# Attention a's levels in 32-row groups of the array, reciprocals between block transposes, attention b's output without a transpose

## The chip, the cores and the metric

One core of one Trainium2 chip runs the whole program. The metric is the device time of one execution in microseconds, and the figure for a kernel is the median of its runs. The engines are named as the profile names them: PE is TensorE, PEld its weight loads, DVE VectorE, ACT ScalarE, POOL GpSimd, SP SyncE.

## What is computed

A batch of 4 rows, each 512 tokens by 128 channels, goes through attention a, a mixture-of-experts network, attention b, and the network again, each added to the row.

```python
# attention a, per head (4 heads of 32): a decayed linear attention
A = w[:, None] * A + k_t[:, None] * v_t[None, :]      # state, token by token
z = w * z + k_t
out_t = (q_t @ A) / sum(q_t * z)                      # q, k = exp(rmsnorm(...))
y = (sigmoid(xg @ Wg.T) * out) @ Wo.T
# attention b, 16 heads: q, k of 16 features, v of 64, scores 1 + s/4 + (s/4)^2/2, causal
y = tril(taylor(q) @ taylor(k).T) @ v
y = y * rsqrt(mean(y * y) + 1e-5) * g
out = y.reshape(tokens, 1024) @ Wo.T
# the network: softmax over 8 experts, the best two, relu(x @ w1 + b1) @ w2 + b2, weighted
```

## The kernel before, in words

**Stages.** The work of one row is cut into named steps: `STEPS_A` for attention a, `STEPS_B` for attention b, `STEPS_F` for the network, `STEPS_M` and `STEPS_N` for the layer norms ahead of a and b, and `STEPS_S` for the setup of constants and weights. `PHASES` pairs the steps of two rows, so that one row's network runs beside another row's attention, and `TURNS` is a written string of digits that says from which list the next step is taken. Every engine walks through the same merged list and does its own part of each step, so the string sets the order on all five engines at once. The slots are `first` (norm and attention a of row 0, with the setup), then twice `a1_f0`, `b0_f1`, `b1_g0` in a loop over pairs of rows, `a0_g1` between the two turns of the loop, and `g1` (a network alone) at the end.

**PSUM.** There are eight banks of 128 x 512. `bank_uses` gives every product a bank and its place in the order of uses; the semaphores filled0 to filled7 and drained0 to drained7 count these. Attention b takes banks 1 to 4 in a ring and bank 0 for what lasts longer.

**Attention a.** Tokens less than four apart are done as lags with products summed over a head's channels by `headsum`. Pairs of tokens further apart, inside a chunk of 128 tokens, are done in five levels, with blocks of 4, 8, 16, 32 and 64 tokens (`LEVELS`). For level i, `a_klev` (POOL, line 536) scales the lower halves of the keys by powers of the decay. `q_times_w` scales the upper halves of the queries and copies them once per head, with zeros for the other three heads (`whead`), which makes 1024 columns: by DVE at line 1118 for levels 0 and 1 (steps a_q0, a_q1), by POOL at line 556 for levels 2 to 4. PE (line 803) multiplies the two, four products per level, with all 128 rows as contraction and 256 columns. DVE (line 1153) copies what the level's mask lets through into `pmat`, with four instructions of 256 columns per level. Levels alternate between banks 0, 1 and banks 2, 3. POOL makes the operands of a level only when PE has finished the level two before, as the buffers are two. The states that pass from chunk to chunk come at lines 813, 1160 and 1163, and a_y (lines 823 and 826) puts all together. The denominators come from `headsum` times 512 columns (line 789), each the same in the 32 rows of a head; `a_rden` (line 1135) takes the reciprocal of all of them.

**Attention b's end.** `b_wo` (line 951) adds eight products, with the weights stationary and 512 token columns moving, so the output stands with channels on the partitions. ACT copies it out (line 717), PE transposes it in four parts (line 739), and DVE adds it to the row (line 1335).

**Matrix products in fp32.** In the trace every product of fp32 operands has two records of PE and two weight loads; products of the split fp32r operands have one.

Of the kernel before, what the change touches and what calls it, by code (L numbers as in the profile page):

```python
# [51 lines left out]
P = 128  # L52
# [30 lines left out]
STEPS_B += ["b_rT3", "b_wo4", "b_wo5", "b_rb6", "b_rb7", "b_wo6", "b_wo7", "b_out", "b_outT"]  # L83


def bank_uses():
# [14 lines left out]
    for s in STEPS_B:  # L101
# [11 lines left out]
        elif s == "b_wo0":  # L113
            b.append(("b_o", 0))
            continue
        elif s[:4] in ("b_ss", "b_rb") or (s[:3] == "b_v" and s[3:].isdigit()) or s == "b_outT":
            new = [s]
        else:
            continue
# [4 lines left out]
    for phase in (a, f, b, m, n_):  # L124
        n = [0] * 8
        for use, bank in phase:
# [15 lines left out]
    "first": "2020220121211331111112311111111112112",  # L142
    "a1_f0": "010111110011100111110010011100010110101101111011110202020",
    "b0_f1": "0010001000000101100110101101001100000110000110000101001000110101100010100000111000001001000020000020"
             "00020000",
    "b1_g0": "1000010001000010101011001101000101000110000111000011010000101100110200010000011010000100100000200000"
             "00000020",
    "a0_g1": "001100111110011110111001000011001101110121111011110102020",
# [3 lines left out]
def in_turns(slot):  # L152
# [13 lines left out]
    "a_att": 1, "a_klev": 5, "a_kst": 1, "a_lagp": 4, "a_nrm": 1, "a_pmat": 1, "a_qlev": 2, "a_qlev_pool": 3,  # L166
# [3 lines left out]
    "f_xhat": 1, "m_mv": 1, "m_rstd": 1, "m_xhat": 1, "n_mv": 1, "n_rstd": 1, "n_xh": 1, "n_xhat": 1, "n_xl": 1, "step_a_dve": 4,  # L170
# [5 lines left out]
def hybrid_block_kernel(nc: bass.Bass, a, out):  # L176
    with ExitStack() as ctx:
# [25 lines left out]
        whead = sb("whead", [P, HA, 64])  # L203
        pairsel = sb("pairsel", [P, 32])
        half, sgn = sb("half", [P, 1]), sb("sgn", [P, 1])
        lmask = sb("lmask", [P, len(LEVELS), 64], U8)
# [47 lines left out]
        qlev = cut(0, 4).rearrange("p (a n) -> p a n", a=2)  # L254
        klev = sb("klev", [P, 2, T])
        qst, kst = cut(23), cut(24)
        kstT = cut(25).rearrange("p (c n) -> p c n", c=CH)
        rden, ysum, gr, att = cut(26), cut(27), cut(28), cut(29)
# [24 lines left out]
        boT = cut(0)  # L283
# [9 lines left out]
        bank = [ctx.enter_context(nc.psum_tensor(f"bank{i}", [P, 512], F32)) for i in range(8)]  # L293
# [78 lines left out]
        def run(k, eng, steps):  # L372


            def slot(items, last):
                for name, x in items:
# [4 lines left out]
                    if name in ("a_out", "b_outT", f"f_moe{E - 1}", "m_xT", "n_xT"):  # L381
                        k.end(name[0])
# [993 lines left out]
```

## Time and profile before

| | |
|---|---|
| time, median of 3 runs | 662.33 us (658.48 to 663.79) |
| time of the profiled execution | 662.73 us |
| its span, first to last instruction | 661.0 us |
| PE busy | 562.4 us, 85% |
| weight loads busy | 405.0 us, 61% |
| DVE busy | 418.2 us, 63% |
| ACT busy | 269.1 us, 41% |
| POOL busy | 233.3 us, 35% |
| mean granted TensorE clock | 0.957 |

The slots take: `first` 0 to 64.5 us, `a1_f0` to 132.2, `b0_f1` to 219.3, `b1_g0` to 306.3, `a0_g1` to 372.2, then again `a1_f0` to 442.8, `b0_f1` to 529.9, `b1_g0` to 616.9, and `g1` to 661.0. The ends of PE records are modelled, and records of neighbouring products overlap, so the distance from one start to the next says more of a product's cost than its length.

### The profile page before, as it was taken

Reading aid. Unit: us, or ns where it says so; the run is one execution under the profiler, and the core shown is the slowest. Engines: PE = TensorE matmul, PEld = TensorE weight load, DVE = VectorE, ACT = ScalarE, POOL = GpSimd, SP = SyncE. Lnnn points to the kernel's source line nnn. Section 1 sums busy time; section 2 is a strip of 40 time slices with the busy share of each in tenths; the row PEclk is TensorE's granted clock in tenths of the full one; section 3 lists DMA queues with packets and bytes.
Section 4 is the critical chain, followed back from the end, with each engine's and each line's share of the span. In section 5 each row is a group of like instructions: output and inputs, shape, how many; then the busy total and the mean of one; then the engine's idle time right before and its main releaser. Section 6 shows DMA issues by size and latency. Waiting matters only on the chain. (4 is left out here: it accounts for less than half of the span.)

```text
span 661.0 us, 11572 instructions
## 1 busy us (share of the span) xinstructions
PE 562.4 (85%) x3696; PEld 405.0 (61%) x3696; DVE 418.2 (63%) x1120; ACT 269.1 (41%) x617; POOL 233.3 (35%) x205
## 2 busy tenths in 40 slices
PE   0684799799999899996699479979999889999596
PEld 0453589567665566663489358956576466665385
DVE  8795687575556754666695659577455674566431
ACT  2400342167661486632323043216755166671142
POOL 5244148400336003444148215920133400335023
PEclk9879799999999999999699789999999999999799
DMA  8000000000000000000000100000000000000000
GB/s 282 9 1 0 1 1 1 1 1 2 1 1 2 0 1 2 1 19 15 1 0 1 40 1 1 0 1 1 1 1 1 1 1 1 1 1 17 3 1 17
DMA packets 6663, 7.28 MB, mean 11 GB/s; under 512 B 696, under 2 KB 5824, under 8 KB 6336
## 3 DMA queue, kind: packets, MB, share of 16 engines
q1 hardware_dynamic: 6592, 6.38, 3.1%
q8 instruction: 38, 0.62, 0.4%
q14 instruction: 33, 0.27, 0.1%
HBM read 5.33 MB, written 1.05 MB: 10 GB/s over the span
## 5 line engine op out<-in xcount | busy, mean ns | idle before, releaser
L870 PE MATMUL bank<-w,big 128*128 128x128 f32 x1024 | 127.3, 277 | 3.0 <-DVE big L1254 2.6
L664 ACT ACTIVATE big<-bank,cols 128x512 f32<-128x512 f32 x128 | 87.4, 698 | 102.3 <-PE bank L746 101.3
L870 PEld LDWEIGHTS bank<-w,big 128*128 128x128 f32 x1024 | 121.0, 192 | 11.6 <-issue 8.1
L580 POOL TENSOR_TENSOR x<-x,big 128x512 f32<-128x512 f32 x32 | 43.7, 1365 | 154.5 <-DVE x L1245 129.2
L580 POOL TENSOR_TENSOR x<-x,part 128x512 f32<-128x512 f32 x28 | 37.6, 1343 | 92.5 <-DVE part L1254 92.3
L744 PE MATMUL bank<-fxh,w1h 128*128 128x512 f32 x128 | 61.0, 476 | 1.1 <-ACT big L664 1.0
L925 PE MATMUL bank<-big 128*64 128x512 f32 (+3 forms) x384 | 57.0, 439 | 0.0
L585 POOL TENSOR_TENSOR rr<-ssv,mhalf 128x16 f32<-128x16 f32 x16 | 46.6, 2910 | 25.3 <-DVE ssv L1314 25.3
L1306 DVE TENSOR_TENSOR big<-bank,vpre 128x512 f32<-128x512 f32 x32 | 22.1, 692 | 49.7 <-PE bank L925 49.4
L746 PE MATMUL bank<-fxh,w1l 128*128 128x512 f32 x128 | 52.0, 406 | 0.0
L745 PE MATMUL bank<-fxl,w1h 128*128 128x512 f32 x128 | 51.9, 406 | 0.0
L697 ACT ACTIVATE big<-bank 128x512 f32<-128x512 f32 (+1 forms) x96 | 45.1, 545 | 12.6 <-PE bank L910 12.6
L925 PEld LDWEIGHTS bank<-big 128*64 128x64 f32 x384 | 25.4, 136 | 33.1 <-issue 28.4
L1254 DVE TENSOR_TENSOR big<-bank,gate 128x512 f32<-128x512 f32 x32 | 21.9, 683 | 36.1 <-PE bank L870 36.1
L706 ACT ACTIVATE big<-big 128x512 f32<-128x512 f32 x32 | 20.2, 630 | 59.8 <-DVE big L1306 56.4
L1299 DVE SCALAR_TENSOR_TENSOR big<-big,causal 128x512 f32<-128x512 f32 x48 | 31.9, 717 | 17.9 <-ACT big L700 17.9
L803 PE MATMUL bank<-big,klev 128*128 128x256 f32 x160 | 38.0, 381 | 4.7 <-issue 3.8
L1254 DVE TENSOR_TENSOR part<-bank,gate 128x512 f32<-128x512 f32 x32 | 22.0, 687 | 28.0 <-PE bank L870 28.0
L910 PE MATMUL bank<-bigr 32*128 32x128 f32 (+3 forms) x512 | 32.7, 350 | 4.9 <-ACT big L697 2.8
L803 PEld LDWEIGHTS bank<-big,klev 128*128 128x128 f32 x160 | 29.3, 190 | 10.0 <-issue 5.5
L1153 DVE COPY_PREDICATED pbuf<-lmask,bank 128x256 f32<-128x256 uint8 x80 | 29.8, 437 | 6.4 <-PE bank L803 2.9
L744 PEld LDWEIGHTS bank<-fxh,w1h 128*128 128x128 f32 x128 | 25.2, 197 | 13.5 <-issue 7.2
(223 smaller groups left out, 1078.0 us busy)
## 6 DMA issues: line engine op xcount, KB each, us to landing
x<-in_x SPq DMA_DIRECT2D x4, 256.0 KB, 3.1
big<-in_w1L SPq DMA_DIRECT2D x1, 1024.0 KB, 7.3
w<-in_w2L SPq DMA_DIRECT2D x1, 1024.0 KB, 9.7
result<-xout SPq DMA_DIRECT2D x4, 256.0 KB, 2.4
big<-in_WbvT SPq DMA_DIRECT2D x1, 512.0 KB
wbo<-in_WboT SPq DMA_DIRECT2D x1, 512.0 KB
xn<-in_x SPq DMA_DIRECT2D x2, 256.0 KB, 9.4
wa_all<-in_WaT SPq DMA_DIRECT2D x1, 320.0 KB, 3.9
```

Source lines behind the costliest of these rows:

```text
L580: pool.tensor_tensor(y[:, :, :], x[:, :, :], part[n % 2], ALU.add).then_inc(k.gives("f_acc"), 1)
L585: pool.tensor_tensor(rr[:, :, :], ssv[:, :, :], mhalf[:, :].rearrange("p (c a) -> p c a", a=2), ALU.pow)\
L664: act.activation(hbuf[:, i % HBUF, :], bank_of(use)[:, :], ACT.Relu, bias=b1c[:, i:i + 1]).then_inc(drained(use), 1)
L697: act.activation(scores(h, r), bank_of(use)[:, 0:T - r * P], ACT.Square, bias=1.0, scale=0.25).then_inc(drained(use), 1)
L744: mm(o, lhs[0], rhs[0], start=start, stop=False)
L745: mm(o, lhs[0], rhs[1], start=False, stop=False)
L746: return mm(o, lhs[1], rhs[0], start=False, stop=stop)
L803: ins = mm(bank_of(use)[:, c % 2 * 256:(c % 2 + 1) * 256], klev[:, i % 2, cs(c)], qlev[:, i % 2, c * 256:(c + 1) * 256], start=True, stop= ...
L870: ins = mm(bank_of(use)[:, cs(c)], hbuf[:, i % HBUF, cs(c)], w2[:, i, :], start=(i == 2 * n), stop=(i > 2 * n))
L910: ins = mm(bank_of(use)[:, at:at + T - j * P], kk[rows, g % 2, cs(j)], q[rows, g % 2, j * P:T], start=not last, stop=bool(last))
L925: ins = mm(bank_of(use)[DB * u:DB * u + DB, j * P:T], vv[:, j, h * DB:(h + 1) * DB], scores(h, j), start=(j == 0), stop=(j == CH - 1))
L1254: tt(part[n % 2], chunks(bank_of(use)[:, :]), gate[:, :, n:n + 1].broadcast_to([P, CH, C]), ALU.mult).then_inc(drained(use), 1)
```

## The change

The levels of attention a are multiplied head by head: each head's 32 rows of `klev` and `qlev` go to their own group of 32 rows of the array, with 64 query columns per chunk and an output in the bank of that head (0 to 3). Four products become sixteen per level. The queries are no longer copied per head, `whead` is gone, and the operands of the five levels have buffers of their own, so that POOL makes them all in a_products. Two levels share the four banks, level 0, 2, 4 in the left halves and 1, 3 in the right ones. PE does a pair of levels in one step and, ahead of the next pair, waits until DVE has taken both. DVE takes a level out of the four banks with one instruction of 1024 columns. `a_rden` transposes the 512 columns in 32 x 32 blocks, takes the reciprocal of 16 columns, and transposes a broadcast of them back. `b_wo` has 128 token columns of `ysb` stationary and the weights moving, so that the tokens come out on the partitions; ACT's copy and PE's transposes go, and DVE adds straight out of `b_o`. `a_u` moves to bank 4. All strings of `TURNS` are new.

```diff
-STEPS_B += [... "b_wo6", "b_wo7", "b_out", "b_outT"]
+STEPS_B += [... "b_wo6", "b_wo7", "b_out"]
...
-    for i in range(len(LEVELS)):
-        a += [(f"a_s{i}_{u}", 2 * (i % 2) + u) for u in range(2)]
-        a += [("a_u", 2)] if i == 1 else []
-    a += [("a_y", 2), ("a_o", 3)]
+    a += [("a_u", 4), ("a_y", 2), ("a_o", 3)]
...
 def q_times_w(i):
-            w = whead[:, :, 0:n].unsqueeze(1).broadcast_to([P, blocks, HA, n])
-            q = halves(qe, LEVELS[i], True).unsqueeze(2).broadcast_to([P, blocks, HA, n])
+            w = wpow[:, 0:n].unsqueeze(1).broadcast_to([P, T // (2 * n), n])
+            return qlev[:, i, :].rearrange("p (b n) -> p b n", n=n), halves(qe, LEVELS[i], True), w
...
 POOL a_products:
-                a_klev(0)
-                a_klev(1)
+                for i in range(len(LEVELS)):
+                    a_klev(i)
+                    if i >= 2:
+                        pool.tensor_tensor(*q_times_w(i), ALU.mult).then_inc(k.gives("a_qlev_pool"), 1)
...
 PE a_level:
+                if i % 2:
+                    return
+                if i == 0:
+                    for use in ("a_ks", "a_r1", "a_r23", "a_den"):
+                        pe.wait_ge(drained(use), k.done(use))
+                else:
+                    pe.wait_ge(S("a_levd"), k.at("a_levd", i))
+                for l in range(i, min(i + 2, len(LEVELS))):
...
+                    for c in range(CH):
+                        at = l % 2 * HALF + c * 64
+                        for h in range(HA):
+                            r = slice(32 * h, 32 * h + 32)
+                            ins = mm(bank[h][:, at:at + 64], klev[l][r, cs(c)], qlev[r, l, c * 64:(c + 1) * 64], start=True, stop=True)
...
 DVE a_rden:
-                dve.reciprocal(rden, bank_of("a_den")[:, :]).then_inc(drained("a_den"), 1)
+                dve.transpose(denT, bank_of("a_den")[:, :]).then_inc(drained("a_den"), 1)
+                dve.reciprocal(rdT[:, :], denT.rearrange("p (b l) -> p b l", l=32)[:, :, 0]).then_inc(k.gives("step_a_dve"), 1)
+                dve.transpose(rden.rearrange("p (b l) -> p b l", l=32), rdT[:, :].unsqueeze(2).broadcast_to([P, T // 32, 32]))
...
 DVE a_level:
-                for u in range(2):
-                    for c in range(2):
-                        ins = dve.copy_predicated(o, m, d)
+                d = banks[:, 0:HA, i % 2 * HALF:(i % 2 + 1) * HALF].rearrange("p h (b n) -> p h b n", n=n)
+                dve.copy_predicated(o, m, d).then_inc(k.gives("a_levd"), 1)
...
 PE b_wo:
-                ins = mm(bank_of("b_o")[:, :], wbo[:, p, :], ysb[:, p, :], start=(p == 0), stop=(p == NPAIR - 1))
+                for c in range(CH):
+                    ins = mm(bank_of("b_o")[:, cs(c)], ysb[:, p, cs(c)], wbo[:, p, :], start=(p == 0 and c == 0), stop=(p == NPAIR - 1 and c == CH - 1))
```

The new strings put the steps in these orders where the prediction speaks of them:

```
first   before: s_mask m_stats s_pow m_xhat s_w0 s_lo0 m_xT a_mix s_w1 a_proj s_lo1 a_norm a_scale ... a_level4 a_y s_lo2 a_att a_out
first   after:  m_stats s_mask m_xhat m_xT a_mix s_pow s_w0 a_proj a_norm a_scale s_lo0 ... a_level4 a_y m_xhat s_lo1 a_att s_w2 m_xT s_lo2 a_out
a0_g1   before: a_mix a_proj f_stats f_xhat a_norm a_scale f_xT f_logits f_softmax f_tile0 ... a_level4 f_moe7 a_y m_xhat a_att m_xT a_out
a0_g1   after:  f_stats a_mix a_proj f_xhat f_xT f_logits f_softmax f_tile0 a_norm a_scale ... a_level4 f_moe6 a_y a_att f_moe7 m_xhat m_xT a_out
a1_f0   before: ... f_moe5 a_level3 f_tile14 f_tile15 f_moe6 f_moe7 a_level4 n_stats a_y n_xhat a_att n_xT a_out
a1_f0   after:  ... f_moe5 f_tile14 f_tile15 f_moe6 a_level2 a_level3 f_moe7 a_level4 a_y n_stats n_xhat a_att n_xT a_out
```

## Rows read from the trace of the kernel before

**Rows 1.** Windows, four slots; columns: length, busy us per engine, PEclk, DMA, GB/s

```profile
0.00:64.50 64.50, 32.65 (x149) 22.61 (x149) 50.32 (x160) 12.72 (x32) 28.74 (x46) 0.92 0.23 75
64.50:132.20 67.70, 57.54 (x344) 48.14 (x345) 47.79 (x131) 17.94 (x42) 31.22 (x27) 0.90 0.00 1
132.20:219.30 87.10, 82.59 (x581) 53.65 (x579) 53.00 (x134) 47.55 (x110) 24.29 (x16) 1.00 0.01 1
306.30:372.20 65.90, 54.78 (x340) 44.68 (x340) 47.98 (x128) 18.08 (x42) 31.70 (x29) 0.92 0.03 9
```

**Rows 2.** Groups by line and form, PE: xcount, busy us, mean ns, idle before

```profile
L870 PE MATMUL bank<-w,big 128*128 128x128 f32 x1024 | 127.3, 277 | 3.0 <-DVE big L1254 2.6 <-DVE part L1254 0.4
L803 PE MATMUL bank<-big,klev 128*128 128x256 f32 x160 | 38.0, 381 | 4.7 <-issue 3.8 <-ACT big L642 0.7 <-DVE big L1135 0.2
L951 PE MATMUL bank<-big,wbo 128*128 128x512 f32 x64 | 30.9, 605 | 1.1 <-DVE big L1331 1.1
```

**Rows 3.** Timeline of attention b's scores: start us, length us, instructions merged

```profile
192.18 0.54 PEld L910 LDWEIGHTS bank<-bigr 32*128 32x128 f32 x16 [0.17 <-issue]
192.18 0.68 PE L910 MATMUL bank<-bigr 32*128 32x256 f32 x16
192.79 0.19 PEld L870 LDWEIGHTS bank<-w,big 128*128 128x128 f32 x1
```

**Rows 4.** Timeline of slot first, its levels

```profile
44.45 0.43 DVE L1153 COPY_PREDICATED pbuf<-lmask,bank 128x256 f32<-128x256 uint8 x1
47.58 1.89 PE L803 MATMUL bank<-big,klev 128*128 128x256 f32 x8
52.23 1.97 PE L803 MATMUL bank<-big,klev 128*128 128x256 f32 x8 [2.75 <-issue]
58.27 0.42 PE L826 MATMUL bank<-pbuf,big 128*32 128x128 f32 x8 [1.07 <-DVE pbuf L1153]
```

**Rows 5.** Groups by line and form, DVE

```profile
L1153 DVE COPY_PREDICATED pbuf<-lmask,bank 128x256 f32<-128x256 uint8 x80 | 29.8, 437 | 6.4 <-PE bank L803 2.9 <-issue 2.7 <-DVE pbuf L1153 0.2
L1135 DVE RECIPROCAL big<-bank 128x512 f32<-128x512 f32 x4 | 13.4, 3348 | 0.0
L1118 DVE TENSOR_TENSOR big<-big,whead 128x1024 f32<-128x1024 f32 x8 | 10.7, 1343 | 0.0
L1310 DVE STREAM_TRANSPOSE sst<-bank 128x256 f32<-128x256 f32 x16 | 7.0, 438 | 1.6 <-PE bank L934 1.6
L1124 DVE TENSOR_TENSOR big<-bank,big 128x512 f32<-128x512 f32 x4 | 2.7, 686 | 0.2 <-PE bank L781 0.2
L1129 DVE TENSOR_TENSOR big<-bank,big 128x256 f32<-128x256 f32 x4 | 1.7, 417 | 0.1
```

**Rows 6.** Groups by line and form, POOL

```profile
L556 POOL TENSOR_TENSOR big<-big,whead 128x1024 f32<-128x1024 f32 x12 | 28.4, 2363 | 0.0
```

**Rows 7.** Line 1108's instructions: duration ns min/median/max, first and last start, forms

```profile
L1108 DVE SCALAR_TENSOR_TENSOR big<-big,wpow x16: 432/950/1456, 31.4 to 399.7; 128x512 f32<-128x512 f32 x4, 128x384 f32<-128x384 f32 x4, 128x256 f32<-128x256 f32 x4, 128x128 f32<-128x128 f32 x4
```

**Rows 8.** Timeline of slot first, its beginning

```profile
8.02 1.04 POOL L512 TENSOR_TENSOR rstd<-ve,mhalf 128x4 f32<-128x4 f32 x1
13.36 1.12 DVE L1080 TENSOR_SCALAR xhat<-x,mv,rstd 128x128 f32<-128x128 f32 x4
25.13 0.17 DVE L1094 TENSOR_SCALAR nrme<-nrm 128x8 f32<-128x8 f32 x1 [3.29 <-POOL nrm L528]
```

**Rows 9.** Timeline of the end of slot b0_f1

```profile
217.97 0.66 PE L739 MATMUL bank<-ident,big 128*128 128x128 f32 x4 [0.69 <-ACT big L717]
218.66 0.69 DVE L1335 TENSOR_TENSOR x<-x,bank 128x512 f32<-128x512 f32 x1 [1.35 <-PE bank L739]
219.49 0.47 PE L744 MATMUL bank<-bxh,wqkh 128*128 128x512 f32 x1 [0.87 <-DVE x L1335]
```

**Rows 10.** Timeline, PE's longest wait in slot a0_g1

```profile
315.81 2.08 PE L767 MATMUL bank<-big,wa_all 128*128 128x512 f32 x2 [4.24 <-DVE big L1100]
```

**Rows 11.** Windows: before a1_f0's end, and behind that wait; columns as in rows 1

```profile
116.00:132.00 16.00, 11.85 (x99) 9.37 (x98) 9.42 (x31) 1.91 (x3) 7.01 (x7) 1.00 0.00 1
316.00:324.00 8.00, 6.59 (x18) 4.36 (x19) 3.30 (x12) 0.77 (x3) 0.00 (x0) 0.50 0.00 0
```

More of the change, by code:

```diff
@@ L115, in bank_uses @@
             continue
-        elif s[:4] in ("b_ss", "b_rb") or (s[:3] == "b_v" and s[3:].isdigit()) or s == "b_outT":
+        elif s[:4] in ("b_ss", "b_rb") or (s[:3] == "b_v" and s[3:].isdigit()):
             new = [s]
@@ L141 @@
 TURNS = {
[L142 to L148, printed above, removed]
+    "first": "0200122111213111111111121111132123212",
+    "a1_f0": "001111011011101100111010001011011101001111111110010022020",
+    "b0_f1": "1010000001000010011101010110000101000111000101110000010000101100110000111000011010000000000002000002"
+             "0002000",
+    "b1_g0": "1001000001000100110110110101000110010001001001110000010000101011012100000000101100000100010000000000"
+             "0002002",
+    "a0_g1": "100111110012110100111011100100011111010110010111101001220",
 }
@@ L291, in hybrid_block_kernel @@
         rTs = [sb(f"rTs{i}", [P, HALF], F32R) for i in range(2)]
-        bank = [ctx.enter_context(nc.psum_tensor(f"bank{i}", [P, 512], F32)) for i in range(8)]
+        banks = ctx.enter_context(nc.psum_tensor("banks", [P, 8, 512], F32))
+        bank = [banks[:, i, :] for i in range(8)]
         sems = {}
@@ L1013, in s_pow @@
                 dve.wait_ge(S("pool_setup"), 2 * len(LEVELS) + 2)
-                copy(lmask[:, :, :], lmask_f)
+                for c in range(CH):
+                    copy(lmask[:, :, c * 64:(c + 1) * 64], lmask_f)
                 dve.wait_ge(S("w"), 1)
@@ L1024, in s_pow @@
                     n *= 2
-                for h in range(HA):
-                    r = slice(32 * h, 32 * h + 32)
-                    ins = copy(whead[r, h, :], wpow[r, 0:64])
-                settled(ins)
             def s_lo(i):
@@ L1061, in step @@
                     else:
-                        use = "b_outT" if last else "a_o"
+                        use = "b_o" if last else "a_o"
                         dve.wait_ge(drained(use), k.before_slot(use))
@@ L1295, in b_s @@
                 for u in range(GB):
-                    for i in (n - 2, n - 1, n):
-                        dve.wait_ge(drained(f"b_s{i}_{u}"), k.done(f"b_s{i}_{u}"))
+                    last_in = {BANK_USES[f"b_s{i}_{u}"][0]: f"b_s{i}_{u}" for i in (n - 2, n - 1, n)}
+                    for use in last_in.values():
+                        dve.wait_ge(drained(use), k.done(use))
                     d = diagonals(GB * g + u)
```

85 lines of the change are left out of this document (32 added, 53 removed).

## The prediction

> **What bounds the kernel now.** I read the page first, for the engines' shares, and then asked for the windows of the nine slots, because a share of 85% for PE can hide slots of quite different kinds. It does. In a slot with attention b, PE is busy for 82.6 of 87.1 us at a granted clock of 1.00, so such a slot is as long as PE's work plus some 4 us of idle time [rows 1]. The slots `a1_f0` and `a0_g1` leave PE idle for about 10 us, and their clock is 0.90 to 0.92. There PE's work still sets most of the length, but part goes to chains that run from DVE to PE. The slot `first` has no network beside it: PE is busy for half of it and DVE for 50.3 of 64.5 us. It is a chain of dependent steps, mostly DVE's, and everything taken off that chain comes off the time. So the price of each edit is read in three places: the chain in `first`, PE's work in the three slots with attention a and a network, and the end of each attention b.
>
> **PE's work for the levels.** Before, a level is four fp32 products of 256 columns, eight records. Eight of them take 1.89 us with the last one's full length of 0.38 us in it [rows 2, 4], so they start every (1.89 - 0.38) / 7 = 0.216 us, and a level keeps PE for 8 x 0.216 = 1.73 us, a row's five levels for 8.65 us.
>
> After, a level is 16 products of 64 columns, 32 records, four heads side by side. The trace has no fp32 product in 32-row groups. The nearest are attention b's scores: 16 products in waves of four, one per row group. Their 16 loads of 128 weight columns take 0.54 us, of which one load is 0.18, so the waves follow each other at (0.54 - 0.18) / 3 = 0.12 us, and 0.61 us after the first one started the next full-array load starts [rows 3]. The streams of the last waves have only 128 columns, and yet a wave doesn't get much shorter: a load of 128 weight columns is what it waits for. The new products have the same width of weights, and a stream of a quarter of 0.216, thus 0.054 us. I therefore take the load's 0.12 us for a wave. A level has 32 / 4 = 8 waves. A pair of levels takes 16 x 0.12 plus about 0.1 for the first load, whose time nothing covers, 2.0 us; the single last level takes 1.06. That is 5.1 us a row, 3.5 us less than before. The lower bound is the stream alone, 0.06 us a wave, which gives 0.5 us a level. The upper bound is every record by itself, its load and then its stream, 0.11 + 0.054 = 0.16 us, which gives 32 x 0.16 = 5.2 us a level.
>
> The Trainium skill, in "TensorE: Matmul & The Clock Gate", section "Part 3: Packing small matmuls — row/col tiling", speaks against this change: a weight load overlaps running products only where their row groups differ, and here each head's two records use the same rows one after the other. By that rule a wave would be load plus stream. The trace doesn't agree for the fp32r scores: four waves with nothing overlapped would need 4 x 0.11 us of loads and, by the column counts, 0.32 us of streams, 0.76 us, and they took 0.61 [rows 3].
>
> **DVE's work per row of attention a.** The levels' copies are busy for 29.8 / 20 = 1.49 us a level [rows 5]. One instruction of 1024 columns costs, by the slope of the additions that also read PSUM, (686 - 417) / 256 = 1.05 ns a column [rows 5], 0.44 + 768 x 1.05 / 1000 = 1.24 us, so a level saves 0.25 us, 1.2 us a row. The bounds are 1.0 and 1.75 (four times the length of one). The queries of levels 0 and 1 fall from 1024 to 256 columns, from 1.34 (1.22 where POOL is quiet) to 0.42 us each, 1.6 us less. The reciprocal of 3.35 us becomes a transpose of 512 columns, 0.44 + 0.27 = 0.71 us by the same slope, a reciprocal of 16 columns at 3348 / 512 = 6.5 ns a column and some 0.15 fixed, 0.25 us, and a second transpose of 0.71: 1.7 us, 1.6 us less. The bounds for a transpose are 0.44 and 0.88 us. Against that stands POOL. It now does all operands in a_products, some 7 us at one go, beside DVE's products at line 1108. These took between 0.43 and 1.46 us [rows 7], and the long ones are those under which POOL was running. I put 0.7 us a row for it. POOL's own work shrinks, as twelve products of 2.36 us [rows 6] become ones of about 0.8, and its operands no longer wait for PE.
>
> **The slot `first`, the chain.** At its start rstd is ready at 9.06 us and xhat begins at 13.36 [rows 8], because DVE does s_pow in between. After, xhat comes at once and s_pow goes behind a_mix, where DVE waited for the norms: before it had an idle 3.29 us just ahead of 25.13, and s_lo0 and s_lo1 lay in the same stretch, which now go elsewhere. s_pow takes nearly 6 us there and the norms come some 5 us after a_mix, so it gives back a little: 4.0 us less at a_scale. From the products to the end of a_rden DVE's chain is shorter by 1.6 + 1.6 - 0.7 = 2.5 us. The levels took from 44.45 to 58.27, 13.8 us, and 2.75 us of it was PE waiting for POOL's operands of level 3 [rows 4]. After, the first pair's products lie partly under a_rden (1 us sticks out), then come two copies 2.5, the second pair 2.0 with a_state beside it, two copies 2.5, the last level 1.06 and its copy 1.24, and waits of 0.1: 10.8 us, 3.0 less. In the tail m_xhat of 1.1 us and s_lo1 are now queued on DVE ahead of a_att while PE does a_y, and s_lo2 ahead of a_out; they outlast their cover by between nothing and 3 us, I take 1.3. The slot: -4.0 - 2.5 - 3.0 + 1.3 = -8.2 us.
>
> **The two slots `a1_f0`.** The order of PE at their start is unchanged. At the end the second pair now stands behind f_moe6, f_moe7 covers part of its two copies, and a_level4 waits for the rest: I count waits of 0.9, 1.4, 1.0 and 1.0 us against four of about the same size before. So PE's 3.5 us count in full: -7.0 us.
>
> **The slot `a0_g1`.** The same 3.5 us, and the wait of 4.24 us for a_scale [rows 10] now has f_xT, f_logits and f_tile0 ahead of it. The gain lies between 0 and 4.24; since a wait of some 3 us remains in `a1_f0`, where PE's order was always like that, and a_att now has f_moe7 beside it, I take 3.0. Sum: -6.5 us.
>
> **The ends of attention b.** In `b0_f1` PE waits 0.69 us for ACT's copy, transposes for 0.66, and then waits 0.87 until DVE has drained the bank of the ring that b_q0 wants next [rows 9]. All three go, 2.2 us. The new form of b_wo has 64 records of 128 columns per row, at 127.3 / 1024 = 0.124 us [rows 2] 7.9 us, against 30.9 / 4 = 7.7: 0.3 us more with its extra loads. Net -1.9, twice: -3.8 us. Behind `b1_g0` comes a_mix, for which f_stats is now ahead on DVE, so there the end gains nothing and pays 0.3; ahead of `g1` the row's sum is ready 1.2 us sooner. Together -0.9 us. The fewer waits in b_s cost sequencer time alone, and the new order of the network's steps in these slots can win or lose a part of the 4 us in which PE is idle; I take nothing for both.
>
> **Sum.** -8.2 - 7.0 - 6.5 - 3.8 - 0.9 = -26.4 us, against the profiled execution's 662.7 us (span 661.0, and 1.7 around it; the median of the runs is 662.3): 636 us.
>
> **The rivals.** *Cheaper waves.* If loads hide and the stream alone counts, a level takes 0.5 us: 15 levels beside networks x 0.48, and 1 to 2 us in `first`, give 628 us. For it: streams that short are in no row; against: the waves of 128 columns. *Load and stream in turn.* A wave of 0.16 us instead of 0.12: 8 x 0.04 x 20 = 6.4, 642 us; this is the page's rule. *No gain on PE.* If the two passes of a head go out before the next head's and products start in order, each head costs a load, 16 x 0.11 = 1.75 us a level as before, and 3 x 3.5 + 2 are lost: 649 us. Against: a_y's fp32 products in column groups, also head by head, put 8 records into 0.42 us [rows 4]. *The clock.* The pairs make PE wait for DVE twice more in each of three slots. After the wait of 4.24 us the clock was 0.50 for 8 us in which PE was busy for 6.59 [rows 10, 11], work of half that at the full clock: 3.3 us each, six times: 656 us. Against: the four waits of 0.9 to 1.35 us at the end of `a1_f0` left it at 1.00 [rows 11]. *Slower: every small product pays alone.* If neither loads nor heads overlap in fp32, a level costs 5.2 us, 84 us more in all: 720 us. From 1.35 us more a level, 2.4 us, or 74 ns a record, the kernel is no faster than before. Against it is the same row of a_y, 0.42 us for 8 records.
>
> **How the numbers follow.** The forecast has 0.59 (its own range 626 to 646), cheaper waves 0.10, load and stream in turn 0.07, no gain on PE 0.10, the clock 0.09, slower 0.05. The range 620 to 652 takes in the first four, 0.86. About 1% is what a measurement of this kernel can tell from no change. The first four are faster, 0.86; the clock's case lies at the edge and counts as the same; slower is the last one.
>
> **What would show it.** In the profile after: the level products' records, 640 in number, with a pair of levels spanning 2.0 us (1.1, 2.7, 3.5 or over 10 by the rivals); the copies at 1.24 us each; the transposes at 0.71; `first` ending near 56 us; `a1_f0` near 64 us with PE idle for 10 us; `a0_g1` near 59; b_q0 following b_wo7 without a wait; a clock of 1.00 around the levels. What would prove it wrong is a row-group product that doesn't keep the waves' pace, or new waits for the copies that are much longer than the 1 to 1.4 us counted.

## The result: 655.3 us, and the profile after

| | before, same chip | after |
|---|---|---|
| time, median of 4 runs each | 660.42 us (658.48 to 663.79) | 655.29 us (651.66 to 656.28) |
| ratio, 95% interval | | 0.989 (0.984 to 0.994) |
| profiled execution, its span | 662.73, 661.0 us | 656.28, 654.5 us |
| PE busy | 562.4 us | 559.3 us |
| mean granted TensorE clock | 0.957 | 0.927 |

The forecast was 636 us and the range 620 to 652, so the time lies outside it: faster by 1.1%, where 4% was expected. The two medians by themselves would give 0.992; a second batch gave 655.48 us and a ratio of 0.989 (0.986 to 0.992), so the small gain is real. The ratios use fast runs alone, which leaves out those more than 1.5% above the fastest of the same kernel.

Windows of the profile after, columns as in [rows 1]: the slots `first`, `a1_f0`, `b0_f1`, `a0_g1`, and then three stretches of 12 us, two in `first` and one at the end of `a1_f0`.

```profile
0.00:59.20 59.20, 32.43 (x269) 24.34 (x269) 43.80 (x145) 12.62 (x32) 26.61 (x46) 0.78 0.25 82
59.20:127.70 68.50, 58.22 (x463) 47.53 (x464) 45.26 (x116) 18.02 (x42) 26.34 (x27) 0.82 0.01 1
127.70:215.10 87.40, 82.73 (x630) 59.22 (x629) 53.08 (x133) 47.27 (x110) 24.27 (x16) 1.00 0.00 1
301.00:362.50 61.50, 49.55 (x460) 41.19 (x460) 45.17 (x114) 17.87 (x43) 31.39 (x31) 0.95 0.04 10
36.00:48.00 12.00, 8.11 (x129) 7.51 (x126) 6.22 (x15) 0.00 (x0) 3.44 (x5) 0.50 0.01 1
48.00:60.00 12.00, 8.20 (x62) 5.13 (x58) 8.97 (x18) 0.60 (x1) 1.93 (x2) 0.50 0.01 1
116.00:128.00 12.00, 9.81 (x85) 6.84 (x86) 8.07 (x26) 0.60 (x1) 2.48 (x3) 0.58 0.01 2
```

Read the last three lines first. The clock is 0.50 through all of `first` from 36 us on, and 0.58 at the end of `a1_f0`, where it was 1.00 before [rows 11]. (Half of full speed is the lower of the two levels that the clock takes; 0.58 is a mean of both.) In `a1_f0` PE is busy for 58.2 us against 57.5 before [rows 1], although the levels have less work: the work went, and the clock took it back. Some of this PE work has 128 rows: a_y and the transposes behind it keep PE busy for 3.81 of the 4 us from 52 us on, at 0.50 too.

The single costs are as predicted. Timeline of the profile after, PE: a pair of levels in `a1_f0` at full clock, then the end of that slot, and below the dots the first two pairs in `first`.

```profile
110.95 2.01 PE L797 MATMUL banks<-big 32*128 32x64 f32 x64
112.89 2.05 PE L863 MATMUL banks<-w,big 128*128 128x128 f32 x16
115.93 1.12 PE L797 MATMUL banks<-big 32*128 32x64 f32 x32 [0.99 <-DVE pbuf L1141]
118.74 0.66 PE L819 MATMUL banks<-pbuf,big 128*32 128x128 f32 x8 [1.69 <-DVE pbuf L1141]
...
34.79 2.55 PE L797 MATMUL banks<-big,klev 32*128 32x64 f32 x64 [2.49 <-DVE big L1121]
37.27 1.65 PE L806 MATMUL banks<-big 128*128 128x128 f32 x6
40.04 3.69 PE L797 MATMUL banks<-big 32*128 32x64 f32 x64 [1.12 <-DVE pbuf L1141]
46.50 1.98 PE L797 MATMUL banks<-big 32*128 32x64 f32 x32 [2.77 <-DVE pbuf L1141]
```

The same pair of levels takes 2.01 us at 110.95 and 3.69 at 40.04; the first pair of all, at 34.79, has the fall of the clock inside it. DVE's part, groups by line and form, has the lengths that were worked out:

```profile
L1141 DVE COPY_PREDICATED pbuf<-lmask,banks 128x1024 f32<-128x1024 uint8 x20 | 25.4, 1271 | 20.1 <-issue 19.8
L1104 DVE TENSOR_TENSOR big<-big,wpow 128x256 f32<-128x256 f32 x8 | 6.9, 904 | 0.0
L1125 DVE STREAM_TRANSPOSE big<-rdT 128x512 f32<-128x512 f32 x4 | 2.8, 712 | 0.1
L1121 DVE STREAM_TRANSPOSE big<-banks 128x512 f32<-128x512 f32 x4 | 2.8, 702 | 0.0
```

**Where the time went.** I cut each slot into windows of 4 us and took, for each, PE's busy time times (1 - granted clock). That is an estimate of what a clock below full added to PE's work. By slot, in us (the lengths are those of the profiled executions, the second half of the loop after the stroke):

| slot | length before | after | change | clock's part before | after | change without it | predicted |
|---|---|---|---|---|---|---|---|
| `first` | 64.5 | 59.2 | -5.3 | 3.7 | 9.0 | -10.6 | -8.2 |
| `a1_f0` | 67.7 / 70.6 | 68.5 / 72.5 | +0.8 / +1.9 | 5.4 / 3.2 | 10.1 / 9.8 | -3.9 / -4.7 | -3.5 each |
| `b0_f1` | 87.1 / 87.1 | 87.4 / 87.4 | +0.3 / +0.3 | 0.0 / 0.0 | 0.3 / 0.2 | 0.0 / +0.1 | -1.9 each |
| `b1_g0` | 87.0 / 87.0 | 85.9 / 86.0 | -1.1 / -1.0 | 0.0 / 0.0 | 0.0 / 0.0 | -1.1 / -1.0 | -0.9 with `g1` |
| `a0_g1` | 65.9 | 61.5 | -4.4 | 3.5 | 1.4 | -2.3 | -6.5 |
| `g1` | 44.1 | 46.1 | +2.0 | 2.6 | 3.4 | +1.2 | (above) |
| all | 661.0 | 654.5 | -6.5 | 18.4 | 34.4 | -22.5 | -26.4 |

The clock's part grew by 16.0 us. What is left, 22.5, is close to the predicted 26.4, but in part by luck: `a0_g1` and `b0_f1` gained 4.2 and 3.9 us less than predicted, `first` and `a1_f0` 2.4 and 1.6 more.

### The profile page after: what moved, and what is told of

The parts are those of the page before. It is cut to its first block, busy times and chain, and to the rows that moved or that the text cites. A ratio compares the mean times of both kernels' runs of the same rounds, so it can differ in the third digit from the quotient of the medians.

```text
span 654.5 us, 12850 instructions
## 1 busy us (share of the span) xinstructions
PE 559.3 (85%) x4352; PEld 422.2 (65%) x4352; DVE 405.5 (62%) x1066; ACT 266.6 (41%) x613; POOL 219.2 (33%) x205
## 4 chain that ended last, share of the span: by engine, by line
PE 63%; DVE 19%; issue 11%; ACT 3%; POOL 3%; DVEq 0%; ACTq 0%; POOLq 0%
PE banks L863 13%; PE banks L918 11%; PE banks L730 7%; PE banks L732 5%; PE banks L731 5%; PE banks L903 4%; PE banks L945 4%; PE banks L745 3%; PE banks L725 2%; POOL x L570 1%; PE banks L797 1%; PE banks L819 1%; DVE big L1319 1%; DVE xhat L1066 1%; PE banks L826 1%
## 5 line engine op out<-in xcount | busy, mean ns | idle before, releaser
L863 PE MATMUL banks<-w,big 128*128 128x128 f32 x1024 | 127.0, 277 | 2.4 <-DVE part L1241 1.2
L863 PEld LDWEIGHTS banks<-w,big 128*128 128x128 f32 x1024 | 121.3, 192 | 10.2 <-issue 4.3
L654 ACT ACTIVATE big<-banks,cols 128x512 f32<-128x512 f32 x128 | 86.6, 702 | 89.6 <-PE banks L732 89.5
L730 PE MATMUL banks<-fxh,w1h 128*128 128x512 f32 x128 | 61.4, 480 | 0.1
L918 PE MATMUL banks<-big 128*64 128x512 f32 (+3 forms) x384 | 57.0, 439 | 1.5 <-DVE big L1287 1.4
L731 PE MATMUL banks<-fxl,w1h 128*128 128x512 f32 x128 | 52.2, 407 | 0.0
L732 PE MATMUL banks<-fxh,w1l 128*128 128x512 f32 x128 | 52.1, 407 | 0.0
L687 ACT ACTIVATE big<-banks 128x512 f32<-128x512 f32 (+1 forms) x96 | 45.2, 546 | 14.1 <-PE banks L903 14.1
L918 PEld LDWEIGHTS banks<-big 128*64 128x64 f32 x384 | 25.6, 136 | 34.3 <-issue 30.7
L903 PE MATMUL banks<-bigr 32*128 32x128 f32 (+3 forms) x512 | 32.7, 350 | 8.3 <-DVE sst L1298 3.8
```

The lines of the kernel that those rows point to most:

```text
L654: act.activation(hbuf[:, i % HBUF, :], bank_of(use)[:, :], ACT.Relu, bias=b1c[:, i:i + 1]).then_inc(drained(use), 1)
L687: act.activation(scores(h, r), bank_of(use)[:, 0:T - r * P], ACT.Square, bias=1.0, scale=0.25).then_inc(drained(use), 1)
L730: mm(o, lhs[0], rhs[0], start=start, stop=False)
L731: mm(o, lhs[0], rhs[1], start=False, stop=False)
L732: return mm(o, lhs[1], rhs[0], start=False, stop=stop)
L863: ins = mm(bank_of(use)[:, cs(c)], hbuf[:, i % HBUF, cs(c)], w2[:, i, :], start=(i == 2 * n), stop=(i > 2 * n))
```

## The experiments

All ratios are to the kernel before, run on the same chip in the same batch.

### The parts one by one

**All edits, the old order of steps.** The changed kernel with the `TURNS` of before (without the step b_outT).

```diff
-    "first": "0200122111213111111111121111132123212",
+    "first": "2020220121211331111112311111111112112",
```

> All edits, but the step order of before (less the transpose step of attention b). Theory A, the new order of steps gives the gain back (the closing m_xhat of a0_g1 behind the last f_moe, the two copies of levels 2 and 3 and the last level close together at the end of a1_f0, with TensorE's clock at half afterwards): this kernel is 8 to 15 us faster than the changed one, 640 to 647 us, and its granted clock is 0.95. Theory B, the row-group levels themselves bring the clock down wherever they stand: the clock stays near 0.93 and the time within 4 us of 655. Theory C, the prediction's sum was right but for the new order's waits in attention b: 650.

Measured: 660.26 us, ratio 0.995 (0.992 to 0.999), `first` 67.6 us at a clock of 0.75. The edits alone give 0.5%; the new order gives the other 0.6%. It makes `first` 8.4 us shorter (67.6 to 59.2), and the other slots together lose 2.3. Theory A is wrong: with the old order the clock is as low as in the changed kernel (0.924, and a clock's part of 35.0 us, worked out as in the table). Theory B has the clock right, and misses the time by 1 us.

**Attention b's output alone**, in the kernel before.

```diff
-                ins = mm(bank_of("b_o")[:, :], wbo[:, p, :], ysb[:, p, :], start=(p == 0), stop=(p == NPAIR - 1))
+                for c in range(CH):
+                    ins = mm(bank_of("b_o")[:, cs(c)], ysb[:, p, cs(c)], wbo[:, p, :], start=(p == 0 and c == 0), stop=(p == NPAIR - 1 and c == CH - 1))
```

> The kernel before with attention b's output alone (tokens on the partitions, no copy, no transposes). By the prediction's terms: 2 x 1.9 + 0.9 = 4.7 us less than before. Rival: the products with 128 moving columns cost more than the transposes, as the changed kernel's b0_f1 slots are 0.3 us longer and not shorter: within 1 us of before.

Measured: 661.28 us, ratio 0.996 (0.991 to 1.000), an interval that takes in both the predicted 4.7 us and next to nothing. The trace tells more: the `b1_g0` slots are 1.6 us shorter, the `b0_f1` slots 0.1 and 1.4, and `g1` is 2.3 longer (46.4). The clock's part is 16.3 us.

**The levels alone**, in the kernel before, with the old order and the old reciprocal. With the products come the single copy per level, the queries without copies per head, and one wait less per bank in b_s.

```diff
+                            ins = mm(bank[h][:, at:at + 64], klev[l][r, cs(c)], qlev[r, l, c * 64:(c + 1) * 64], start=True, stop=True)
```

> The kernel before with the levels in row groups alone (with the single copy per level, the queries not copied per head, one wait fewer per bank in b_s), old order of steps. Theory A: 3 x 3.5 us of TensorE's work and some 5 us in the slot first come off, 12 to 16 us less than before, clock 0.95. Theory B: the clock falls to 0.93 and little is left, 0 to 5 us less.

Measured: 672.49 us, ratio 1.016 (1.009 to 1.023): slower. `first` takes 70.5 us at 0.75. Timeline of that kernel's `first`, DVE's reciprocal and the PE products that wait for it:

```profile
41.24 3.34 DVE L1129 RECIPROCAL big<-banks 128x512 f32<-128x512 f32 x1
44.94 3.47 PE L802 MATMUL banks<-big,klev 32*128 32x64 f32 x58 [5.16 <-DVE big L1129]
```

The first pair needs all four banks, so it now waits until the reciprocal has read its bank, 5.16 us, and then runs at half clock. The levels' edit is no gain by itself, and neither theory foresaw that. Its clock's part is 33.3 us, where the kernel before has 18.4: this edit by itself brings the clock down as the whole change does.

**The reciprocal alone**, in the kernel before.

```diff
-                dve.reciprocal(rden, bank_of("a_den")[:, :]).then_inc(drained("a_den"), 1)
+                dve.transpose(denT, bank_of("a_den")[:, :]).then_inc(drained("a_den"), 1)
+                dve.reciprocal(rdT[:, :], denT.rearrange("p (b l) -> p b l", l=32)[:, :, 0]).then_inc(k.gives("step_a_dve"), 1)
+                dve.transpose(rden.rearrange("p (b l) -> p b l", l=32), rdT[:, :].unsqueeze(2).broadcast_to([P, T // 32, 32]))
```

> The kernel before with the denominators' reciprocals of 16 columns between two block transposes alone. 1.6 us of VectorE per row; on the path only in the slot first: 1.6 to 2 us less than before by the prediction. Rival: also worth something beside the networks, 4 to 6 us.

Measured: 663.49 us, ratio 1.000 (0.997 to 1.004). No gain shows, but the interval, 2.1 us less to 2.6 more, doesn't exclude the expected 1.6 to 2 us. The clock's part is 18.5 us.

**The levels taken back**, the rest of the change with its new order.

```diff
+    for i in range(len(LEVELS)):
+        a += [(f"a_s{i}_{u}", 2 * (i % 2) + u) for u in range(2)]
+        a += [("a_u", 2)] if i == 1 else []
```

> The changed kernel with the levels of before (full-array products, queries copied per head, four copies per level), everything else as changed, the new order of steps too. Theory B (the row-group levels bring the clock down): the granted clock is 0.95 or more, and the time is no more than 5 us behind the changed kernel or even ahead of it, 648 to 660. Theory A (the new order does it): the clock stays near 0.93 and the time is 662 or more, as TensorE's and VectorE's savings in the levels are gone.

Measured: 674.45 us, ratio 1.018 (1.013 to 1.024). `first` is 57.7 us at a clock of 0.94, shorter than in the changed kernel, but `a1_f0` takes 73.4 and 76.2 and `a0_g1` 77.4, because the new order lets PE wait for POOL's operands there (one such wait is 4.53 us). So order and levels belong together. The time is far outside what theory B named, and its clock is as theory B has it: the clock's part falls to 25.0 us, although PE waits more. And `first`, in which PE has the most slack, is 1.5 us shorter with levels that cost PE 3.5 us more: the fast levels lose there by the clock. The slot `first` with the levels alone, then with all edits in the old order, then with the levels taken back:

```profile
0.00:70.50 70.50, 34.24 (x269) 25.68 (x269) 49.38 (x143) 12.51 (x32) 25.34 (x46) 0.75 0.20 69
0.00:67.60 67.60, 33.73 (x269) 25.07 (x269) 48.44 (x145) 12.62 (x32) 25.26 (x46) 0.75 0.21 72
0.00:57.70 57.70, 30.62 (x149) 21.88 (x149) 46.71 (x162) 12.50 (x32) 31.07 (x46) 0.94 0.25 84
```

The clock goes with the levels and not with the order or the other parts.

### The clock

**Filler everywhere.** The changed kernel with products of the identity with itself, 128 rows by 128 columns, in front of levels 2 and 4 and of a_y; their result isn't used.

```diff
+            def filler(n):
+                for _ in range(n):
+                    mm(bank[b][:, 3 * P:4 * P], ident[:, :], ident[:, :], start=True, stop=True)
...
+                if i == 2 and k.it is None:
+                    filler(5)
+                if i == 4:
+                    filler(4)
...
 PE a_y:
+                filler(7)
```

> The changed kernel with full-array products of the identity with itself, whose results nobody reads, where TensorE waits for VectorE's copies: five ahead of level 2 in the slot first, four ahead of level 4 and seven ahead of a_y everywhere. Nothing that is computed changes. If the waits take part in bringing the clock down at the end of a1_f0, it stays at 1.00 there (0.81 in that slot becomes 0.90) and each of these two slots is 3 to 5 us shorter: 645 to 650 us in all. If the row-group products alone do it, the clock stays at half there and the kernel is 1 to 3 us slower than the changed one.

Measured: 653.18 us, ratio 0.987 (0.982 to 0.993). `first` takes 54.0 us at 0.90 instead of 59.2 at 0.78: 5.2 us less for work that was added, and the clock's part there falls by the same 5.2 (9.0 to 3.8). At the end of `a1_f0` the clock still falls, but it is back after some 3 us instead of 7 to 10; the slot takes 67.0 us, against 68.5 and 65.9 in two traces without filler, so the expected 3 to 5 us didn't come there. And `a0_g1` is 68.8 instead of 61.5, so that the whole gains only 2 us and misses the 645 to 650.

**m_xhat's place.** The end of `a0_g1` in the changed kernel, timeline with DVE, POOL and PE:

```profile
355.41 3.49 DVE L1066 TENSOR_SCALAR xhat<-xn,mv,rstd 128x128 f32<-128x128 f32 x4
355.58 1.29 POOL L570 TENSOR_TENSOR xout<-x,part 128x512 f32<-128x512 f32 x1 [3.01 <-DVE part L1241]
356.96 1.80 POOL L517 MEMSET pbuf<- 128x2048 f32 x1
358.96 1.12 PE L725 MATMUL banks<-ident,xhat 128*128 128x128 f32 x4 [4.19 <-DVE xhat L1066]
```

The four instructions that make m_xhat take 3.49 us, the sum and the clearing of `pmat` on POOL lie right beside them, and PE waits 4.19 us. The Trainium skill, in "SBUF — State Buffer", section "SBUF: two separate sides", says of the port pair that VectorE and GpSimd share: "The shared pair is an exclusive lock, not a bandwidth split". The trace agrees, as one of the four lasts 1286 ns beside POOL's 1294, and the next 1964 beside its 1802, where one alone takes 341. The next run takes m_xhat ahead of f_moe6 in that slot (some expectations further down call the step a_xhat).

```diff
-    "a0_g1": "100111110012110100111011100100011111010110010111101001220",
+    "a0_g1": "100111110012110100111011100100011111010110010111102100120",
```

> The changed kernel with one step of slot a0_g1 elsewhere: m_xhat ahead of f_moe6 in place of behind f_moe7, where its four instructions took 3.5 us beside POOL's sum and clearing of pmat and TensorE waited 4.2 us for them. Theory: the wait goes and the clock stays up until a_out: 3 to 5 us less than the changed kernel, 650 to 652. Rival: the wait for a_out takes its place (the row's loads and the loop's turn are next): within 1 us.

Measured: 648.27 us, ratio 0.979 (0.975 to 0.984), `a0_g1` 57.0 us instead of 61.5, PE idle there for 7.7 us instead of 12.0. The total fell by 7 us, where 3 to 5 were expected; 4.5 of them lie in this slot. m_xhat takes 1.10 us (timeline of that kernel):

```profile
348.59 1.10 DVE L1066 TENSOR_SCALAR xhat<-xn,mv,rstd 128x128 f32<-128x128 f32 x4
```

**Both, with more filler.** As the last, with filler everywhere, ten products ahead of level 0 and eight ahead of level 2 in `first`.

```diff
+                if i == 0 and k.it is None:
+                    filler(10)
```

> The filler products of f1 (ten more ahead of level 0 and eight in place of five ahead of level 2 in the slot first) and the early m_xhat of h1 together. If both theories hold the slot first also keeps its clock from the levels on and loses 3 to 5 us, and the sum is 636 to 644 us. If the filler doesn't hold the clock: as h1, plus 1 to 4 us.

Measured: 650.68 us, from 645.21 to 655.3, ratio 0.981 (0.973 to 0.988): no better than m_xhat's place alone (0.979), and far from the 636 to 644 of two theories that add up. In the first filler run `a0_g1` took 68.8 us; filler that stands beside a network isn't free.

**The changed kernel again**, as the yardstick of its batch; nothing is edited.

> The changed kernel itself, as the yardstick of the three that run with it. Every theory: 655 us, within 2, ratio 0.99 to the kernel before.

Measured: 655.48 us, ratio 0.989 (0.986 to 0.992). In its profiled execution `first` takes 61.5 us at 0.73 and the first `a1_f0` 65.9 at 0.89, where the earlier one had 59.2 at 0.78 and 68.5 at 0.82. So where a dip falls moves by some us from execution to execution, the sum hardly.

**Filler in two slots.** m_xhat early, and filler in `first` and `a1_f0` only (`k.last` is true in the other slot with attention a, `a0_g1`).

```diff
+                if k.last:
+                    return
```

> The changed kernel with a_xhat of the slot a0_g1 ahead of f_moe6, and with products of the identity with itself (128 columns, into a bank in which nothing lies yet; their result is not used) in the slots first and a1_f0 alone: five ahead of level 2 and in first alone too four ahead of the pair of levels 4 and 5 and seven ahead of a_y, the last two in a1_f0 also. They compute nothing of the output. The clock: the waits between short bursts are what lets it fall; filled, first takes 54 to 56 us at 0.90 instead of 59 to 60 at 0.75 to 0.78, a1_f0 about 67, a0_g1 57 as in the run without filler there: 4 to 6 us under the 648.3 of that run, 642 to 645. The rival, that the run with a_xhat moved was fast because its dips fell in cheap places: filler only moves the dips, total 648 or more, with a0_g1 or a1_f0 of the second layer longer by what first gains.

Measured: 645.48 us (640.42 to 649.0), ratio 0.976 (0.972 to 0.980). The profiled execution is the one of 640.42. Windows of `first` and of two stretches in it:

```profile
0.00:54.00 54.00, 30.09 (x301) 23.06 (x301) 43.52 (x145) 12.51 (x32) 26.58 (x46) 0.90 0.27 90
...
36.00:48.00 12.00, 10.29 (x159) 9.35 (x155) 8.29 (x21) 0.00 (x0) 3.04 (x5) 0.86 0.01 1
48.00:56.00 8.00, 4.46 (x44) 3.07 (x45) 7.93 (x16) 0.60 (x1) 2.00 (x2) 0.87 0.00 0
```

and the timeline of its levels, with the filler at line 789:

```profile
36.33 1.24 PE L822 MATMUL banks<-big 128*128 128x128 f32 x6
37.36 2.34 PE L789 MATMUL banks<-ident 128*128 128x128 f32 x10
39.63 2.27 PE L813 MATMUL banks<-big 32*128 32x64 f32 x64
41.83 1.16 PE L789 MATMUL banks<-ident 128*128 128x128 f32 x8
44.71 1.12 PE L813 MATMUL banks<-big 32*128 32x64 f32 x32 [1.71 <-DVE pbuf L1158]
```

The clock fell here too, to 0.60 between 36 and 40 us, but came back to 0.97 by 44, and the single level takes 1.12 us instead of 1.98.

**Filler of the levels' own shape.** In `first` of the changed kernel, products of 32 rows and 64 columns, one in each of three row groups: 15, 12 and 21 products at the three places of the full filler, put there to last about as long.

```diff
+                    for h in range(1, HA):
+                        r = slice(32 * h, 32 * h + 32)
+                        mm(bank[4 + h][:, 3 * P:3 * P + 64], ident[r, :], ident[r, 0:64], start=True, stop=True)
```

> The changed kernel with extra products in the slot first alone, all of the shape of the levels' own (32 rows, 64 columns, one product in each of three row groups, 15 of them ahead of level 2, 12 ahead of levels 4 and 5, 21 ahead of a_y; their result is not used). They last about as long as the full products of the filler run. If it is only the waiting that lets the clock fall, first is 54 to 56 us at 0.90, as with full products, and the total 651 to 653. If the clock follows how much of the array works, and 32-row products count for less, first stays at 59 us or more with a clock of 0.78 or less, and the total is 655 to 657.

Measured: 658.54 us, ratio 0.993 (0.990 to 0.996), `first` 62.2 us at 0.75, no shorter than without any filler (59.2 and 61.5 us in two executions). The same two stretches of this kernel:

```profile
36.00:48.00 12.00, 11.21 (x167) 10.68 (x163) 5.98 (x14) 0.00 (x0) 3.31 (x5) 0.50 0.01 3
48.00:56.00 8.00, 7.75 (x100) 6.39 (x102) 4.94 (x11) 0.00 (x0) 0.00 (x0) 0.50 0.01 2
```

PE is busy for 19 of the 20 us and the clock is 0.50 all the while; with full products it was busy for 14.8 and the clock was 0.86. So my theory that the waits let the clock fall, and that anything which fills them cures it, has fallen. It had already dipped once before the first of these products, at 28 to 32 us, but was back at 0.86 when the levels began; through the levels it fell, and 48 filler products of their shape (96 records) didn't bring it back. Full ones did. The other traces bear this out. In all seven traces of kernels with the new levels and no full filler, this one among them, the clock stays at 0.50 for 27 to 34 us on end from the levels of `first` on, into the next slot. In the kernels with the old levels, and in those with full filler, no such stretch in `first` is longer than 10.2 us.

**Is the loss the change's?** The kernel before with the same full filler, at the same places in `first` and `a1_f0`.

```diff
+                if i == 2 and k.it is None:
+                    filler(5)
+                if i == 4:
+                    filler(4)
```

> The kernel before, with full products of the identity with itself (128 columns; their result is not used) in first and a1_f0, at the places they have in the filled changed kernel: five ahead of level 2 in first, four ahead of level 4 and seven ahead of a_y in both. Theory: before, the clock was at one half in first only until 44 us, ahead of most of these places, so the filler gives little there: first 63 to 65 us, total 660 to 664. What the changed kernel gains by filler was then lost by the change. Rival: filler is worth the same anywhere; first is about 5 us shorter and the total 655 or less.

Measured: 665.73 us, ratio 1.006 (1.003 to 1.008). The kernel before gains nothing by filler and pays for it, a little more than was expected: `first` 65.6 us instead of 64.5. Its levels are full products already [rows 4]. Beside it, in the same batch, the changed kernel with full filler in the two slots and m_xhat early once more:

> The changed kernel with a_xhat of a0_g1 ahead of f_moe6 and full filler products in first and a1_f0, once more, beside the kernel before with the same filler: 645.5, within 3; if the theory holds it is 2.5 per cent under the kernel before and 2.5 under the filled kernel before.

Measured: 643.09 us, ratio 0.972 (0.969 to 0.976), the fastest version found, 3.4% under the filled kernel before. Its clock's part, worked out as above, is 16.0 us; the filled kernel before has 18.3, the changed kernel without filler 34.4.

Without filler `first` took 59.0 to 61.5 us in four traces of the same code, with full filler 54.0 to 58.3. In the medians of the whole, full filler in two slots is worth 3 to 5 us.

**The change alone, with the clock held.** As the filled kernel, with m_xhat where the change puts it.

```diff
-    "a0_g1": "100111110012110100111011100100011111010110010111102100120",
+    "a0_g1": "100111110012110100111011100100011111010110010111101001220",
```

> The changed kernel, all its step orders as they are, with the full products of the identity with itself (their result is not used) in first (five ahead of level 2) and in first and a1_f0 (four ahead of the pair of levels 4 and 5, seven ahead of a_y). It differs from the filled changed kernel of the last runs only in where a_xhat of a0_g1 stands. If the wait for a_xhat is a loss of its own, a0_g1 takes 60.5 to 61.5 us instead of 55.9 and the total is 647 to 650, and the change with the clock held is worth 16 to 18 us against the filled kernel before (665.7). If the held clock alone shortens a0_g1, it takes 57 or less and the total is 643 to 645.

Measured: 651.34 us, ratio 0.984 (0.980 to 0.989), `a0_g1` 62.9 us, so the wait for m_xhat is a loss of its own: 5.9 and 8.3 us against the two runs with m_xhat early (medians 645.48 and 643.09). Against the filled kernel before, one batch earlier on a kernel before of the same 662 us, the change is worth 665.7 - 651.3 = 14.4 us, less than the 16 to 18 I expected; against the kernel before without filler it is 10.7. Its clock wasn't fully held: `first` took 58.3 us at 0.85, where the same code took 54.0 and 56.4 in the other two, and its clock's part is 21.2 us.

### The order in b0_f1

**The step order of before in `b0_f1`**, with m_xhat early.

```diff
-    "b0_f1": "1010000001000010011101010110000101000111000101110000010000101100110000111000011010000000000002000002"
+    "b0_f1": "0010001000000101100110101101001100000110000110000101001000110101100010100000111000001001000020000020"
```

> The changed kernel with a_xhat of a0_g1 ahead of f_moe6 and with the step order that b0_f1 had in the kernel before. If the new order of b0_f1 is what made TensorE wait 4.7 us in that slot instead of 3.0, each of the two b0_f1 slots is 1.5 us shorter (87.4 to 85.9) and the total 3 us under 648.3, so 645.3. If the waits come from the other edits of attention b, the slots stay at 87.4 and the total at 648.

Measured: 648.46 us, ratio 0.979 (0.975 to 0.983), against 648.27 of the run it is to be compared with. The two `b0_f1` slots are 87.4 and 87.1 us. Groups of PE in `b0_f1`, the scores, first in the changed kernel and below the dots in this one:

```profile
L903 PE MATMUL banks<-bigr 32*128 32x512 f32 (+3 forms) x128 | 8.2, 349 | 2.3 <-ACT big L687 0.9 <-DVE sst L1298 0.7 <-DVE big L1319 0.6
...
L903 PE MATMUL banks<-bigr 32*128 32x512 f32 (+3 forms) x128 | 8.2, 349 | 0.8 <-ACT big L687 0.5 <-DVE big L1266 0.3
```

PE's idle time is 3.0 us instead of 4.7, as expected, but the slots are no shorter: PE is busy for 84.4 us instead of 82.7, at a clock of 0.98 and 0.99 instead of 1.00. The new order costs 1.7 us of waits; in this run a dip at the slot's start, where the clock is 0.59 for 4 us, hid that, and the expected 3 us didn't come. With all edits in the old order both `b0_f1` slots took 86.6 us, of which 0.6 is the clock's part. As the dip stood in both slots of both kernels, whether it belongs to the old order is open, and so is whether the old order would gain.

## Why the prediction was wrong

**The step that failed is the clock**, put aside as a rival with 0.09 and taken as 1.00 around the levels in the forecast. I dismissed it by one row, the stretch 116 to 132 us in which four waits of 0.9 to 1.35 us left the clock at 1.00 [rows 11]. In that stretch the levels were full products of 128 rows. The changed kernel has waits of much the same size at the same place (0.99 and 1.69, the second longer than any of the four), but products of 32 rows between them, and there the clock is 0.58. The argument carried a row over to another kind of work. Of the 20.0 us between the forecast and the profiled execution, 16.0 are the clock's and 3.9 the other terms'. The rival's time, 656 us, came out, and six dips of 3.3 us, some 20 us, are near the 16.0 by which the clock's part grew. That is in part luck: the rival put the dips into `a1_f0` and `a0_g1`, and 5.3 us of the growth lie in `first`, while the clock's part of `a0_g1` fell by 2.1. Its mechanism did not hold either: filled waits alone don't keep the clock, by the filler of the levels' own shape. That the levels' edit brings the clock down is shown by the kernel with the levels alone. That it is their shape and not the shortness of their bursts is what the two fillers suggest, for `first`; in `a1_f0`, where PE works for 1.12 us between the two waits and the old level for 1.89 [rows 4], no filler of 32 rows was tried, nor were levels of another shape with the same waits. Open too is why a_y's 128-row products, with 3.81 of 4 us busy, left it at 0.50 in `first`.

**The price of the levels on PE held.** Predicted 2.0 us a pair and 1.06 the single level; measured 2.01 and 1.12, so waves 0.112 us apart against 0.12. The Trainium skill, in "TensorE: Matmul & The Clock Gate", section "Part 3: Packing small matmuls — row/col tiling", lets a weight load overlap running products only if their row groups differ, which would have made a wave load plus stream and the pair 2.7 us. The trace doesn't agree, as far as the estimates of load and stream hold: 64 records in 2.01 us, with the two records of each head in the same rows. *Load and stream in turn*, *no gain on PE*, *cheaper waves* and *slower* are all ruled out by this row.

**DVE's terms held.** The level's copy 1.27 us for 1.24, the transposes 0.70 and 0.71 for 0.71, the reciprocal of 16 columns 0.25 for 0.25. Mis-sized was the scaling of the queries, 0.90 us on average for 0.42, which runs beside POOL's operands.

**`first`** was to be 8.2 us shorter and is 5.3. xhat comes at 8.80 us and nrme at 20.41, 4.7 earlier than before [rows 8] (predicted 4.0). The whole shortfall is behind 36 us, at half clock; in the filled kernels the slot takes 54.0 to 58.3 us, 6.2 to 10.5 less than before.

**`a1_f0`** was to gain 3.5 us twice and lost 0.8 and 1.9 (in the second execution it gained 1.8 and lost 1.8). PE's idle time was about right (10.3 us for 10.2 before), and the 3.5 us of work did go; the clock's part grew by 4.7 and 6.6.

**`a0_g1`** was to gain 6.5 and gained 4.4, of which 2.1 is the clock's. The levels' part came; of the 3.0 us counted for the waits, the wait for a_scale gave 1.4 (4.24 to 2.83 us). What I left out is that the new order lays m_xhat beside POOL's sum and its clearing of `pmat`: 3.49 us instead of 1.1, and 4.19 us of waiting. Taking it away gave 7 us in the median and 4.5 in this slot.

**`b0_f1`** was to gain 1.9 twice and lost 0.3. The three waits at the end went, as predicted, but I took nothing for the new order of the network's steps, and it costs 1.7 us of new waits, most of them for the scores. The gain beside it was smaller than put, too: in the old order the slot came to 86.6 us, 0.5 less than before, or 1.1 without the clock's part. A term put at nothing without a row was as large as the gain beside it.

**`g1`** is 2.0 us longer. In the changed kernel DVE stands for 2.15 us ahead of its statistics, put down to issue, where before the statistics followed the row's sum at once. The kernel with attention b's output alone has it (46.4), the one with the levels alone in part (45.3), the one with the levels taken back doesn't (44.0), nor the one with the reciprocal alone (44.2). The cause is open, and no run was made for it.

## What to carry to other kernels

A granted clock of 1.00 beside some waits is evidence only for the kind of work that stood between them: before replacing full-array products by row-group ones in a stretch that also waits, price that stretch at both clocks, and after it look at the windows' clock before anything else. When PE's busy time stays while its work falls, look for it in the clock, and a few full-array products with an unused result in the slack can buy some of it back (here 1 to 7 us in `first`, 3 to 5 in all), though not beside work that fills PE. When steps are put in a new order, check for each DVE step what POOL does at that moment, and price the waits of a new order instead of taking nothing for them.

## What the runs showed of the hardware that was not expected

- Row-group products of 32 rows and 64 columns with PE busy for 11.21 of 12 us went at a granted clock of 0.50; full products interleaved with the same levels went at 0.86.
- Full-array work that computes nothing made a slot shorter: 54.0 us instead of 59.2. In the new levels' kernels without it, one stretch from `first` on at a clock of 0.50 lasted 27 to 34 us; with it, or with the old levels, 10.2 at most.
- 64 fp32 records in four row groups, with 128 weight columns each, take 2.01 us at full clock and 3.69 at half.
- A DVE instruction of 0.34 us lasts 1.29 beside a POOL sum of 1.29 us and 1.96 beside a POOL memset of 1.80.
- The same code in `first` took 54.0, 56.4 and 58.3 us in three kernels, with the clock at 0.90, 0.91 and 0.85, so the length of a slot in one trace is worth about 2 us either way.
